# The attention output product as three half-precision products instead of one in float32

### Which function is being tuned?

```python
h = patches @ W_embed + b_embed + pos_embed            # 196 tokens of 256
h = concatenate([h, txt], axis=1)                      # 324 tokens
# attention, on layernorm(h)
scores = einsum('bnhd,bmhd->bhnm', q, k) * D
ret = einsum('bhnm,bmhd->bnhd', scores, v)
ret = (ret - mu) * rsqrt(var + EPS)
ret = ret.reshape(B, S, HIDDEN) * gn_w + gn_b
gated = x @ W1
out = gated * sigmoid(gated) + ret
h = h + out @ W2                                       # the product that changes
# experts, on layernorm(h): top-81 tokens for each of 8 experts and each image
h = h + moe(layernorm(h))                              # 256 -> 1024 -> gelu -> 256
```

### Which lines change?

The product of step 10 takes f16 operands. `oT` is split into a leading part by ScalarE and a trailing part by VectorE, into the storage of `rT`; W2 is split once at the start. Three f16 matmuls then replace each float32 product. A power of two from a bound on `oT` (taken from W1 and the norm's gain and bias) is folded into `gn` and into the factor of the gated term, and is undone in the addition to `h`.

```diff
-        w2g = sb("w2g", [P, DH, D])
-        undo = sb("undo", [P, 3])
+        w2h = sb("w2h", [P, 2, DH, D], F16)
+        undo = sb("undo", [P, 5])
...
+        oh = rT[:, :, :].rearrange("p h n -> p (h n)").bitcast(F16).rearrange("p (k h n) -> p k h n", k=2, h=DH)
...
                 def mix(i):
-                    pe.wait_ge(c_oT, i + 1)
+                    pe.wait_ge(c_olo, i + 1)
                     for c, (t0, n) in enumerate(CH):
                         o, bank = (D * c, 2) if c < 2 else (0, 3)
                         for hf in range(DH):
-                            last = pe.matmul(pa[0:n, bank, o:o + D], oT[:, hf, t0:t0 + n], w2g[:, hf, :],
-                                             start=hf == 0, stop=hf == DH - 1)
+                            for k, (wp, op) in enumerate(PASSES):
+                                last = pe.matmul(pa[0:n, bank, o:o + D], oh[:, op, hf, t0:t0 + n], w2h[:, wp, hf, :],
+                                                 start=hf == 0 and k == 0, stop=hf == DH - 1 and k == 2)
                     last.then_inc(M_W2, 1)
...
+                            act.activation(w2h[:, 0, :, :], w2g, ACT.Copy, scale=ascale[:, 3:4]).then_inc(c_w2hi, 1)
...
+                    elif p == 9:
+                        act.wait_ge(c_oT, i + 1)
+                        act.copy(oh[:, 0, :, :], oT[:, :, :]).then_inc(c_ohi, 1)
...
+                    dve.tensor_reduce(aam[:, 3:4], w2g, AX.XY, ALU.max, apply_absolute_value=True).then_inc(c_aam, 1)
...
+                    dve.tensor_scalar(gn[:, :, :], gn[:, :, :], ascale[:, 2:3], None, ALU.mult)
+                    dve.tensor_tensor(omag, unw, ascale[:, 2:3], ALU.mult)
...
+                    dve.wait_ge(c_w2hi, 1)
+                    dve.scalar_tensor_tensor(w2h[:, 1, :, :], w2g, ascale[:, 3:4], w2h[:, 0, :, :], ALU.mult,
+                                             ALU.subtract)
...
                         last.then_inc(c_oT, 1)
+                        dve.wait_ge(c_ohi, i + 1)
+                        dve.tensor_tensor(oh[:, 1, :, :], oT[:, :, :], oh[:, 0, :, :], ALU.subtract).then_inc(c_olo, 1)
...
-                    dve.tensor_tensor(h2[0:HP, i % 2, 0:2, :],
-                                      pa[0:HP, 2, :].rearrange("p (c d) -> p c d", c=2),
-                                      h[0:HP, i % 2, 0:2, :], ALU.add)
-                    dve.tensor_tensor(h2[:, i % 2, 2, :], pa[:, 3, 0:D], h[:, i % 2, 2, :], ALU.add)\
+                    dve.scalar_tensor_tensor(h2[0:HP, i % 2, 0:2, :],
+                                             pa[0:HP, 2, :].rearrange("p (c d) -> p c d", c=2), unmix[0:HP, :],
+                                             h[0:HP, i % 2, 0:2, :], ALU.mult, ALU.add)
+                    dve.scalar_tensor_tensor(h2[:, i % 2, 2, :], pa[:, 3, 0:D], unmix, h[:, i % 2, 2, :],
+                                             ALU.mult, ALU.add)\
                         .then_inc(c_h2, 1)
...
-                            last = pool.tensor_scalar(s2b[:, hf, :], s2[:, hf, :], unw, gn[:, 1, hf:hf + 1],
+                            last = pool.tensor_scalar(s2b[:, hf, :], s2[:, hf, :], omag, gn[:, 1, hf:hf + 1],
                                                       ALU.mult, ALU.add)
```

More of the change, by code:

```diff
@@ L288, in build @@
         gateT = sb("gateT", [P, DH, NE])
-        unq, unw, unth = (undo[:, k:k + 1] for k in range(3))
+        unq, unw, unth, unmix, omag = (undo[:, k:k + 1] for k in range(5))
         wsc = sb("wsc", [P, NE, 3])
@@ L382, in build @@
         wT = sc[:, 0, 0:2 * DH, :]
-        aam, aamr, apw, apinv, ascale = (sb("attn_" + n, [P, 2]) for n in ("am", "amr", "pw", "pinv", "scale"))
+        w2g = yT[:, :, 0:D]
+        aam, aamr, apw, apinv, ascale = (sb("attn_" + n, [P, 4]) for n in ("am", "amr", "pw", "pinv", "scale"))
+        bound = sb("attn_bound", [P, 2])
         am = sb("am", [P, 2, 2])
@@ L423, in build @@
             sem("c_" + n) for n in ("xT_hi", "xT", "q", "k", "rT", "kt", "th", "s2", "s2b", "state"))
-        c_scA, c_scB, c_sq, c_ss, c_rg, c_rn, c_oT, c_h2 = (
-            sem("c_" + n) for n in ("scA", "scB", "sq", "ss", "rg", "rn", "oT", "h2"))
+        c_scA, c_scB, c_sq, c_ss, c_rg, c_rn, c_oT, c_h2, c_ohi, c_olo, c_w2hi = (
+            sem("c_" + n) for n in ("scA", "scB", "sq", "ss", "rg", "rn", "oT", "h2", "oT_hi", "oT_lo", "w2_hi"))
         c_st2, c_mv2, c_rs2, c_xs, c_hi, c_lo, c_x2T, c_lg = (
@@ L435, in build @@
         p_out = [sem("p_out0"), sem("p_out1")]
-        s_v = sem("s_v")
+        s_v, s_b = sem("s_v"), sem("s_b")
         def patches(t, j, c):
@@ L1006, in scale_weights @@
                                       ALU.mult)
+                    dve.tensor_reduce(aam[:, 2:3], pf[:, 2, DH * NE:NSMALL], AX.X, ALU.max, apply_absolute_value=True)
                     dve.tensor_reduce(vsum[:, :], aw32[:, RV, :, :], AX.X, ALU.add).then_inc(s_v, 1)
@@ L1022, in scale_weights @@
                     dve.tensor_reduce(aam[:, 1:2], aw32[:, RG:NR, :, :].rearrange("p k h n -> p (k h n)"),
-                                      AX.X, ALU.max, apply_absolute_value=True).then_inc(c_aam, 1)
-                    dve.tensor_scalar(w2g[:, :, :], w2g[:, :, :], 0.5, None, ALU.mult)
+                                      AX.X, ALU.max, apply_absolute_value=True)
+                    dve.tensor_reduce(aam[:, 3:4], w2g, AX.XY, ALU.max, apply_absolute_value=True).then_inc(c_aam, 1)
                     dve.wait_ge(c_aamr, 1)
@@ L1027, in scale_weights @@
                     dve.wait_ge(s_v, 4)
+                    dve.tensor_scalar(bound[:, 0:1], aamr[:, 1:2], 2.0 * D, None, ALU.mult).then_inc(s_b, 1)
+                    dve.wait_ge(s_b, 1)
+                    dve.scalar_tensor_tensor(aamr[:, 2:3], aamr[:, 2:3], 14.0, bound[:, 0:1], ALU.mult, ALU.add)\
+                        .then_inc(s_b, 1)
+                    dve.wait_ge(s_b, 2)
                     dve.tensor_scalar(apw[:, :].bitcast(I32), aamr[:, :].bitcast(I32), 0x7F800000, None,
@@ L1031, in scale_weights @@
                     dve.reciprocal(apinv[:, :], apw[:, :])
-                    dve.tensor_scalar(undo[:, 0:2], apw[:, :], 2.0 ** -14 / XS, None, ALU.mult)
+                    dve.tensor_scalar(undo[:, 0:2], apw[:, 0:2], 2.0 ** -14 / XS, None, ALU.mult)
                     dve.tensor_scalar(undo[:, 2:3], apw[:, 1:2], 2.0 ** -15 / XS, None, ALU.mult)\
@@ L1036, in scale_weights @@
                     dve.tensor_scalar(ascale[:, :], apinv[:, :], 2.0 ** 14, None, ALU.mult).then_inc(s_v, 1)
+                    dve.scalar_tensor_tensor(unmix, apw[:, 2:3], 2.0 ** -29, apw[:, 3:4], ALU.mult, ALU.mult)
+                    dve.wait_ge(s_v, 7)
+                    dve.tensor_scalar(gn[:, :, :], gn[:, :, :], ascale[:, 2:3], None, ALU.mult)
+                    dve.tensor_tensor(omag, unw, ascale[:, 2:3], ALU.mult)
                     dve.wait_ge(d_decay, 16)
```

### What did one profiled run look like?

The page is one execution under the profiler, slowest core; times in us unless marked ns, Lnnn a source line. Parts: engine busy times, 40 slices in busy tenths (PEclk is TensorE's granted clock), DMA queues, the critical chain, the costliest instruction groups (busy, mean ns, idle before and its releaser), DMA issues. The chain is left out here.

```text
span 2060.1 us, 37991 instructions
## 1 busy us (share of the span) xinstructions
PE 1714.7 (83%) x15037; PEld 1335.9 (65%) x15037; DVE 1292.3 (63%) x3275; ACT 808.1 (39%) x1502; POOL 759.1 (37%) x598
## 2 busy tenths in 40 slices
PE   3665776759997999979997999889997999789887
PEld 2554665657775777757775777667775777566576
DVE  3667686866668565766566666756676666844422
ACT  1121434334443344434442444424443444335455
POOL 0001232135432544244432543244424543265354
PEclk8766888769998999989998999989998999899999
DMA  9765498657876778757776888757776787355575
GB/s 132 158 136 102 58 236 172 150 124 167 162 154 123 152 135 160 150 136 159 158 156 109 170 161 159 147 105 156 160 153 143 150 161 155 80 147 159 150 212 158
DMA packets 215466, 304.60 MB, mean 148 GB/s; under 512 B 60642, under 2 KB 189882, under 8 KB 196858
## 3 DMA queue, kind: packets, MB, share of 16 engines
q1 hardware_dynamic: 139186, 123.86, 37.7%
q10 hardware_dynamic: 20552, 135.65, 19.4%
q0 software_dynamic: 55552, 42.68, 13.2%
HBM read 242.52 MB, written 59.41 MB: 147 GB/s over the span
## 5 line engine op out<-in xcount | busy, mean ns | idle before, releaser
L764 PE MATMUL pf<-xin,wr 128*128 128x324 f16 (+1 forms) x3456 | 486.1, 289 | 72.5 <-ACT h1f L902 60.0
L1383 POOL DMA_INDIRECT out_dram<-y,slout x200 | 360.5, 1803 | 432.8 <-ACT y L930 372.4
L786 PE MATMUL pf<-h,wr 128*128 128x324 f16 (+1 forms) x3456 | 486.2, 296 | 0.0
L764 PEld LDWEIGHTS pf<-xin,wr 128*128 128x128 f16 x3456 | 311.9, 98 | 204.3 <-ACT h1f L902 81.6
L1236 DVE SCALAR_TENSOR_TENSOR h<-h1f,wsc,h 128x648 f16<-128x648 f32 (+1 forms) x288 | 243.3, 846 | 312.4 <-ACT h L910 309.8
L786 PEld LDWEIGHTS pf<-h,wr 128*128 128x128 f16 x3456 | 327.2, 102 | 115.1 <-issue 0.6
L1368 POOL DMA_INDIRECT xg<-x_split,idx x256 | 263.6, 1030 | 302.2 <-PE pf L744 146.2
L902 ACT ACTIVATE h1f<-pf,wsc 128x324 f32<-128x324 f32 (+1 forms) x576 | 276.3, 496 | 169.9 <-PE pf L764 163.7
L919 ACT COPY yT<-pf 128x324 f32<-128x324 f32 (+1 forms) x144 | 57.2, 399 | 593.0 <-PE pf L786 593.0
L565 PE MATMUL pa<-we,xt 128*98 128x256 f32 x768 | 176.3, 387 | 0.0
L910 ACT ACTIVATE h<-h1f,wsc 128x648 f16<-128x648 f32 (+1 forms) x216 | 167.5, 775 | 7.0
(11 more groups left out here) (146 smaller groups left out, 2229.8 us busy)
## 6 DMA issues: line engine op xcount, KB each, us to landing
wr<-w_split ACTq DMA_DIRECT2D x128, 1024.0 KB, 6.7
xt<-in_x_dram SPq DMA_DIRECT2D x160, 196.0 KB, 6.6
xt<-in_x_dram SPq DMA_DIRECT2D x96, 189.0 KB, 12.0
w_split<-wr SPq DMA_DIRECT2D x16, 1024.0 KB, 6.2
raw<-in_L_ffn_w_dram SPq DMA_DIRECT2D x22, 512.0 KB, 9.7
xe<-in_x_dram SPq DMA_DIRECT2D x32, 196.0 KB, 9.4
out_dram<-h SPq DMA_DIRECT2D x32, 196.0 KB
x_split<-xhl SPq DMA_DIRECT2D x32, 196.0 KB
```

Of the source, the lines that this page charges most:

```text
L764: last = pe.matmul(pf[:, m % 2, 0:n], wr[:, e % 2, 0, wp, o:o + P], xin[:, e % 2, hf, xp, 0:n], start=k == 0, stop=k == 5)
L786: last = pe.matmul(pf[:, 2 + dh, 0:n], wr[:, e % 2, 1, wp, o:o + P], hidden(e)[:, hp, f, :], start=k == 0, stop=k == 3 * FO - 1)
L1383: pool.indirect_dma_start(out=out_rows, out_offset=bass.IndirectOffsetOnAxis(ap=slout[0:n, g % 2, e % NE, c:c + 1], axis=0), in_=y[0:n, e ...
```

### How long did it take before?

| | before |
|---|---|
| median of the runs | 2065.89 us |
| the profiled execution | 2061.93 us, span 2060.1 us |
| TensorE (PE) busy | 1714.7 us (83%) |
| VectorE (DVE) busy | 1292.3 us (63%) |
| ScalarE (ACT) busy | 808.1 us (39%) |
| GpSimd (POOL) busy | 759.1 us (37%) |
| granted TensorE clock, mean | 0.918 |

### What did the forecast say?

TensorE was taken to bound the kernel; 34 + 12 us of wait plus 2 us at the start, less 27 us for the shorter product, made 21 us, shaded a little to 2082 us, range 2062 to 2100 us.

### Faster or slower?

Slower: a run takes 2.3% more time than it did.

The changed kernel takes 2113.36 us, median of four runs (2108.83 to 2118.85), against 2064.26 us of the kernel before in the same comparison: ratio 1.0232, 95% interval 1.0194 to 1.027, slower by 49 us. The prediction was 2082 us, with 2062 to 2100 us as its range. The profiled execution of the changed kernel took 2118.85 us, that of the kernel before 2061.93 us, so the two traces differ by 57 us where the medians differ by 49.

What follows compares the result with a forecast made beforehand.

Steps and rivals of the forecast that it cites:

- the credit for the shorter product: TensorE's product: eighteen f16 matmuls at about 2.1 us replace 2.94 us an image, saving 0.85 us, 27 us in all.
- a deduction for later waits: Taken off the 21 us sum: some new wait should replace waits later in the same image; shaded a little, to 2082 us.
- the wait for the two conversions: Before the product, TensorE waits for ScalarE's, then VectorE's pass over oT, some 1.8 us with handovers; 34 plus 12 us.
- the 19 images: Images where TensorE already stands waiting for oT before the product; all of the conversion time lands there, 34 us.
- the other 13: Images where an expert product covers part of the conversions before the product; 0.9 us mean wait each, 12 us.
- The 2 us for the weight split at the start: At the kernel's start, splitting the weight and computing the bound add perhaps 2 us, once.
- busy nine tenths and more: TensorE from the ninth slice on: said to bound the kernel, so any wait inside its in-order list lengthens the run.
- VectorE's later norm: VectorE starts the next image's norm 1.6 us later; expected to be hidden by the expert products.
- The discount: The sum of 21 us was shaded a little, as some new wait should replace later waits in the same image.

### Why was the prediction wrong?

It had the direction and the mechanism of the main cost right: the change was forecast to be slower because TensorE would stand before the product while ScalarE and then VectorE convert the attention output. It missed on the size: 2082 us forecast, at most 2100, and 2113.36 us measured. In terms of its sum, 16 us more than before were forecast and the two traces differ by 57. Of the 41 us between, 27 are the credit for the shorter product, 6 the later gated term, 6 the group ends, 5 a deduction for later waits and 2 the wait itself, less 5 of all else.

**The main cause, the wait for the two conversions.** TensorE now begins the product only after ScalarE and then VectorE have converted its operand, and this is why the kernel is slower. The wait was put at 34 us in the 19 images in which TensorE already stood waiting, and 12 us in the other 13, 46 us in all. Measured, the stretch from the transposes to the product grew by 48.3 us of the 57 between the two traces: 32.0 us in the 19 images, as the chain of 0.73 us on ScalarE and 0.83 us on VectorE with its handovers came out at 1.6 us more in most of them instead of 1.8, and 16.3 us in the 13, as expert work covered 0.4 us there and not 0.9. With the conversions and the float32 product kept, making TensorE wait for them took the kernel from 2089.18 to 2133.08 us; letting the matmuls of the leading part start one conversion earlier took the changed kernel from 2113.36 to 2094.74 us, in a kernel that has the same matmuls but not the reference's numbers. The term was right within 2.3 us, in part by luck, as its two halves missed by 2 and 4 us in opposite directions.

**The step that failed: the credit for the shorter product.** The f16 product was to save 0.85 us an image, 27 us in all. In the changed kernel the stretch from the start of the product to the next image's first transposes, where the saving should show, became 0.1 us shorter in sum. Three things took the credit away.

- The size was off. Eighteen matmuls of 256 columns take 2.13 to 2.17 us at full clock, not 2.1, and the float32 product takes 2.75 to 2.83 us at full clock; the 2.94 us that 94.1 us over 32 images gives includes three early images at the lower clock. That is some 0.6 us an image, 19 to 20 us.
- The wait itself lowered the clock. Where TensorE stood idle for 2.3 to 2.5 us ahead of the product, the granted clock fell to 1.2 GHz inside it in 8 of 11 images of the steady part (images 10 to 30); one such product took 3.83 us instead of 2.17. Without the wait the f16 product kept TensorE 72.4 us, with it 88.7 us; the float32 product went from 94.1 to 119.8 us when only the conversions and the wait were put before it. With the f16 product and no conversions to wait for, the stretch from the product to the next image's transposes became 13.7 us shorter, with the wait only 0.1 us. The prediction had no term for the clock.
- What TensorE saves is partly waited for elsewhere. The f16 product alone, with no conversions, gave 2062.19 us against 2064.01, no change, though 21.7 us of busy time were gone. The addition behind it grew from 0.68 and 0.41 us to 0.74 and 0.47 us, as it also undoes the scale, and TensorE then waited for VectorE's gated term in 31 images instead of 14 (5.6 us in that kernel, 5.8 us in the changed one; 0.4 us in the kernels with the old addition). It also waited for the next image's norm in 11 images instead of 3. This was left out of the sum.

**The smaller terms.** The forecast took another 5 us off the sum, because some of the new wait should replace later ones. Little was replaced: in the changed kernel the wait for the next image's norm fell from 7.3 to 6.0 us, and those named above grew. Another 5.7 us arose between the router's product and the next image's scores, at the ends of groups; whether they belong to the change stays open. The 2 us for the weight split at the start are not resolved: the first image's transposes before the product began 1.6 us later in the changed kernel, but 3.1 us later in the kernel with the conversions alone, which splits no W2. And TensorE was said to be busy nine tenths and more from the ninth slice of forty on; it is so in 20 of those 32 slices.

**VectorE's later norm.** It was expected to be hidden by the expert products. In the changed kernel it is hidden, but by the wait before the product rather than by expert work: with the conversions added and no wait for them, TensorE waited for the norm 21.1 us instead of 7.3, and the kernel took 25 us more. So it is not enough that TensorE doesn't wait for the conversions: where they stand in VectorE's list, ahead of the next norm, they cost time too.

**The discount.** The prediction took a little off its sum because new waits might replace later ones in the same image. They did not: the later waits for the attention projections were 36.0 us both before and after, since each begins with a result of TensorE's own and moves along with it.

The sum in hindsight, for the two traces, which are 57 us apart: 48 of wait, 0 net of product and clock, 6 for the longer addition and 6 at the group ends, less 3 elsewhere. The medians are 49 us apart. Why the traces differ by 8 us more is not settled, nor is what of the 6 us at the group ends, where every kernel tried had some more time than the one profile of before, is owed to the change.

### What carries over to other kernels?

Splitting an operand in half precision on the way to a matmul is cheap for TensorE but puts two elementwise passes one behind the other in front of it; compare their time (here 1.6 us) with what the matmuls save (here 0.6 us) before anything else, and see whether TensorE has other work ready in its list at that place. Where it has none, issue the matmuls that need only the first conversion first, in accumulations that don't disturb each other. A wait can also take the gain of the matmul behind it through the clock, so check the granted clock in the products that follow the longest waits.

### What did the runs show that was not expected?

- The clock can fall after a wait of little over two microseconds in the middle of dense work. In images 10 to 30, with 2.3 to 2.5 us of idle time ahead of the product, 8 of 11 products of the changed kernel ran partly at 1.2 GHz, and 7 of 11 of the float32 one with the same wait; with 1.6 us or less none did, in six kernels.
- An unchanged float32 product kept TensorE 94.1 us or 119.8 us; between the two lie the two conversions and the wait for them, and with the conversions alone, without the wait, it kept TensorE 98.0 us.
- One wait hid another. With the conversions added and the float32 product kept, TensorE waited 21.1 us for the late norm as long as it did not wait for the conversions, and 5.2 us once it did.
